# A new order of the calls between the first convolution and the layer loop, with ten products of zeros there in place of fifteen

**Profiler page.** One profiled execution on the slowest core, in us unless ns is written; L12 is line 12 of the kernel. 1 busy time (PEld: TensorE's weight loads), 2 busy tenths in 40 slices (PEclk: granted clock), 3 DMA queues, 4 the chain that ended last, 5 costly groups with the idle time before them and its releaser, 6 DMA issues.

```text
span 453.7 us, 10685 instructions; the slowest of 8 cores (447.5 to 453.7 us)
## 1 busy us (share of the span) xinstructions
PE 359.8 (79%) x3900; PEld 290.1 (64%) x3912; DVE 289.0 (64%) x751; ACT 257.0 (57%) x806; POOL 177.2 (39%) x187
## 2 busy tenths in 40 slices
PE   0041895789878586989898989898989898989887
PEld 0020745679677465867676768685858686868686
DVE  0777759354454845767676767575757575757562
ACT  4942212156663414576766767675858494949462
POOL 0009101624330141638472727272725353444400
PEclk9999998599989959999999999999999999999999
DMA  3999000000000600000060006000600060000000
GB/s 81 296 304 342 3 0 1 1 1 2 1 1 7 233 0 2 1 2 1 1 239 2 1 1 241 1 1 1 239 2 1 1 237 3 2 2 1 1 8 7
DMA packets 4327, 25.82 MB, mean 57 GB/s; under 512 B 971, under 2 KB 2228, under 8 KB 3252
## 3 DMA queue, kind: packets, MB, share of 16 engines
q1 hardware_dynamic: 4276, 25.14, 16.4%
HBM read 25.01 MB, written 0.13 MB: 55 GB/s over the span
## 4 chain that ended last, share of the span: by engine, by line
PE 30%; issue 23%; DVE 22%; ACT 18%; POOL 4%; DMA 1%; POOLq 0%; DVEq 0%; SPq 0%; ACTq 0%
ACT arena L1365 11%; PE pAB L1031 5%; PE pC L1084 5%; DVE arena L1680 4%; ACT arena L1358 3%; DVE pC L1695 2%; DVE pC L1693 2%; PE pD L1007 2%; PE pAB L925 2%; PE pAB L1025 2%; DVE rnT L1697 2%; DVE nm L1749 2%; PE pAB L1109 2%; PE pC L823 2%; PE pC L1077 2%
## 5 line engine op out<-in xcount | busy, mean ns | idle before, releaser
L656 POOL TENSOR_TENSOR arena<-arena,rsum 128x512 f32<-128x512 f32 x44 | 45.8, 1042 | 104.7 <-DVE rsum L1765 104.7
L1365 ACT ACTIVATE arena<-pAB,nm 128x128 f32<-128x128 f32 x192 | 68.6, 395 | 19.1 <-DVE nm L1749 19.1
L650 POOL TENSOR_TENSOR arena<-arena 128x512 f32<-128x512 f32 x48 | 60.1, 1273 | 18.4 <-DVE arena L1680 18.4
L1749 DVE TENSOR_REDUCE nm<-pAB 128x4 f32<-128x512 f32 x48 | 31.6, 683 | 37.8 <-PE pAB L1031 37.8
L1365 ACT ACTIVATION_READ_ACCUMULATOR arena<-pAB,nm 128x1 f32 x192 | 45.0, 234 | 0.0
L1327 ACT COPY arena<-pC 128x512 f32<-128x512 f32 x24 | 13.9, 578 | 52.0 <-PE pC L1084 52.0
L1680 DVE TENSOR_TENSOR arena<-pC,tables 128x1024 f32<-128x1024 f32 x26 | 30.7, 1220 | 6.1 <-ACT arena L1358 6.1
L763 PE MATMUL pAB<-ident_sb,XD 128*128 128x128 f32 x2 | 0.9, 447 | 38.2 <-DVE XD L176 28.8
L1077 PE MATMUL pC<-xsT,WL 128*128 128x128 f32 x208 | 26.6, 283 | 2.6 <-ACT xsT L1350 2.6
L1680 DVE TENSOR_TENSOR arena<-pD,tables 128x1024 f32<-128x1024 f32 x22 | 25.9, 1220 | 4.0 <-issue 3.4
L1120 PE MATMUL pAB<-ident_sb,arena 128*128 128x128 f32 x192 | 27.6, 276 | 0.5 <-POOL arena L656 0.3
(11 more groups left out here) (329 smaller groups left out, 897.0 us busy)
## 6 DMA issues: line engine op xcount, KB each, us to landing
WL<-w_l SPq DMA_DIRECT2D x6, 2624.0 KB, 11.5
arena<-mw SPq DMA_DIRECT2D x1, 2048.0 KB, 17.3
WL<-mw SPq DMA_DIRECT2D x1, 2048.0 KB, 22.3
W<-w SPq DMA_DIRECT2D x1, 972.0 KB
R<-r SPq DMA_DIRECT2D x1, 840.0 KB, 7.5
W<-w SPq DMA_DIRECT2D x1, 568.0 KB, 9.6
rope_sb<-rope SPq DMA_DIRECT2D x1, 384.0 KB
B<-l_b SPq DMA_DIRECT2D x1, 384.0 KB
```

Of the source, the lines that this page charges most:

```text
L650: pool.tensor_tensor(r[:, 4 * x + 1 + half, :], r[:, 4 * x + 1 + half, :], r[:, 4 * x + 3 * (1 - half), :], ALU.add).then_inc(done[f"{name ...
L656: pool.tensor_tensor(prob[:, in_group(g), :], prob[:, in_group(g), :], rsum[:, in_group(g)].unsqueeze(2).to_broadcast([T, 4, T]), ALU.mult ...
L1365: ins = act.activation(prob[:, h, :], group(g)[:, 128 * (h % 4):128 * (h % 4) + 128], ACT.Exp, bias=nm[:, h:h + 1], accum_out=psums[:, h:h ...
L1749: dve.tensor_reduce(nm[:, in_group(g)], chunks(group(g)), AX.X, ALU.max, negate=True).then_inc(done[f"neg{g}"], 1)
```

**Starting point.**

- time, median of 3 runs: 453.58 us (453.5 to 487.6)
- the profiled execution: its own time: 455.45 us
- its span on the slowest core, core 0: 453.7 us
- spans of cores 0 to 7: 453.7, 451.3, 449.6, 451.3, 449.3, 449.7, 447.5, 452.4 us
- busy on core 0: PE, DVE, ACT, POOL: 359.8, 289.0, 257.0, 177.2 us
- mean granted TensorE clock on core 0: 0.966

**Task.**

```python
# layer 0, attention part, of x (16, 128, 128) and ctx (16, 77, 96)
u  = film_in(layernorm(x), topk_attention(x, ctx))    # 4 heads, the 32 largest scores kept
y  = s4d(u)                                           # a long convolution: rfft * rfft -> irfft
y  = film_out(y) + ...;  y = y + gelu(layernorm(y) @ W1 + b1) @ W2 + b2
x  = x + tanh(g_xattn[0]) * layernorm(y)
# layer 0, feed-forward part: 8 experts, 2 per token
combine = one_hot(top2(x @ Wr + br)) * softmax_weights
x  = x + tanh(g_ffn[0]) * sum_e combine[:, e] * (gelu(x @ W1[e] + b1[e]) @ W2[e] + b2[e])
# layer 1, attention part: 16 heads over the context, then
x  = x + tanh(g_xattn[1]) * cross_attention(x, ctx)
# layer 1, feed-forward part: 6 blocks of local attention (16 heads of 64) and a gated MLP
for l in range(6): x = attn(x) + x; x = mlp(x) + x
```

**Patch.** No step's own work changes. The calls of the five engines between the first convolution and the loops stand in a new order, and the products of zeros are dealt out anew; `array_kept_busy` gets an argument that says what it waits for. Its other new argument, `at`, is not used.

- TensorE: 14 products of zeros ahead of `conv_forward(0)` as before, in one call; 6 in place of 12 between `conv_forward(1)` and `conv_back(1)`; then `context(0)` and 2 products ahead of `route_turned(0)`, where before `context(0)` and 3 products stood between `expert_up(0, 0)` and `route_logits(0)`; 2 new products between `values(0, 0)` and `x1_probs_turned(1, 0)`. Ten in all in place of fifteen. Several expert calls trade places.
- GpSimd: the two `layer_tables(0, x)` go from ahead of `f0_out_root(0)` to behind `x1_probs(0)`, and `context_spread(1)` behind them; other tables and turns move a few places.
- VectorE: `f0_out(1)` and `route_in(1)` come ahead of `expert_acc(0, 5)`; `x1_probs_out(0)` and `x1_out(0)` one expert later; `maxima(0, 2)` ahead of `x1_next_centre(1)`; queries and keys of unit 1 trade places.
- ScalarE: `f0_gelu(1)` and `context_out(0)` ahead of `expert_gelu(0, 2)`, and a few such trades.

```diff
@@ gpsimd
             x0_film_out(1)
-            layer_tables(0, 0)
-            layer_tables(0, 1)
             f0_out_root(0)
...
             x1_root(0)
+            x1_probs(0)
+            layer_tables(0, 0)
+            layer_tables(0, 1)
             context_spread(1)
-            layer_tables(1, 0)
-            x1_probs(0)
             x1_out_root(0)
             x1_root(1)
             turned(0, 1, 0)
             x1_probs(1)
-            turned(0, 1, 1)
             turned(0, 0, 1)
             turned(0, 0, 0)
+            layer_tables(1, 0)
+            turned(0, 1, 1)
...
+            turned(1, 0, 1)
+            turned(1, 1, 0)
             turned(1, 0, 0)
+            root_of_variance(0)
             turned(1, 1, 1)
-            turned(1, 1, 0)
-            turned(1, 0, 1)
-            root_of_variance(0)
+            layer_tables(1, 1)
             attended_kept(0)
-            layer_tables(1, 1)
@@ tensor
-            def array_kept_busy(k, n):
-
-                pe.wait_ge(A1b.sem, A1b.at("Q_out", B - 1))
+            kept_busy_after = ((A1b, "Q_out", B - 1), (V4r, "acc", 0), (V4r, "acc", 1), (A5o, "pT", 0), (A5o, "pT", 1))
+
+            def array_kept_busy(stage, at, n):
+
+                S, name, b = kept_busy_after[stage]
+                pe.wait_ge(S.sem, S.at(name, b))
...
-            array_kept_busy(2, 3)
-            array_kept_busy(0, 10)
-            array_kept_busy(3, 1)
+            array_kept_busy(0, 3, 14)
...
             conv_forward(1)
-            array_kept_busy(5, 8)
-            array_kept_busy(1, 4)
+            array_kept_busy(0, 0, 6)
             conv_back(1)
+            context(0)
+            array_kept_busy(0, 1, 2)
             route_turned(0)
             expert_up(0, 0)
-            context(0)
-            array_kept_busy(4, 3)
             route_logits(0)
             expert_up(0, 1)
             f0_turned(1)
+            expert_down(0, 0)
+            f0_up(1)
+            route_weights_turned(0)
             expert_up(0, 2)
-            expert_down(0, 0)
-            route_weights_turned(0)
-            f0_up(1)
...
             values(0, 0)
+            array_kept_busy(3, 2, 2)
             x1_probs_turned(1, 0)
@@ scalar
             route_weights_out(0)
-            expert_gelu(0, 2)
             f0_gelu(1)
             context_out(0)
+            expert_gelu(0, 2)
@@ vector
             expert_acc(0, 4)
-            expert_acc(0, 5)
             f0_out(1)
             route_in(1)
+            expert_acc(0, 5)
             route_centre(1)
...
+            maxima(0, 2)
             x1_next_centre(1)
-            maxima(0, 2)
```

More of the change, by code:

```diff
@@ L724, in _ @@
             probs(1, 0)
-            later_tables(0)
             probs(1, 3)
+            turned(2, 1, 1)
             turned(2, 0, 1)
             turned(2, 0, 0)
-            later_tables(1)
             turned(2, 1, 0)
             root_of_variance(1)
-            turned(2, 1, 1)
+            attended_kept(1)
             later_tables(2)
-            attended_kept(1)
             for h in range(3, UNITS + 2):
@@ L1229, in _ @@
             expert_down(0, 7)
+            expert_up(1, 0)
             route_logits(1)
-            expert_up(1, 0)
             expert_up(1, 1)
+            context(1)
             x1_turned(0)
+            x1_queries(0)
+            expert_up(1, 2)
+            x1_scores(0)
             expert_down(1, 0)
-            x1_queries(0)
-            context(1)
-            x1_scores(0)
             route_weights_turned(1)
-            expert_up(1, 2)
+            route_bias(1)
             expert_up(1, 3)
-            route_bias(1)
             expert_up(1, 4)
@@ L1245, in _ @@
             expert_up(1, 5)
+            expert_up(1, 6)
             expert_down(1, 3)
             x1_probs_turned(0, 0)
+            expert_down(1, 4)
             x1_probs_turned(0, 1)
-            expert_up(1, 6)
-            expert_down(1, 4)
+            expert_down(1, 5)
+            expert_up(1, 7)
             x1_outputs(0)
-            expert_up(1, 7)
             x1_projected(0)
-            expert_down(1, 5)
             expert_down(1, 6)
@@ L1257, in _ @@
             next_turned(0)
+            rows_of(0, 0, 0)
             rows_of(0, 0, 1)
-            rows_of(0, 0, 0)
             x1_turned(1)
@@ L1262, in _ @@
             x1_scores(1)
+            rows_of(0, 1, 1)
             rows_of(0, 1, 0)
-            rows_of(0, 1, 1)
             squares_summed(0)
             values(0, 0)
+            array_kept_busy(3, 2, 2)
             x1_probs_turned(1, 0)
@@ L1274, in _ @@
             next_turned(1)
+            rows_of(1, 0, 0)
             rows_of(1, 0, 1)
-            rows_of(1, 0, 0)
             rows_of(1, 1, 1)
@@ L1606, in _ @@
             x1_turned_out(0)
+            context_out(1)
             x1_queries_out(0)
-            context_out(1)
             expert_gelu(1, 1)
+            route_weights_out(1)
             expert_gelu(1, 2)
-            route_weights_out(1)
             exp_table(0)
@@ L1617, in _ @@
             x1_probs_out(0)
-            x1_attended_out(0)
             expert_gelu(1, 6)
             expert_gelu(1, 7)
+            x1_attended_out(0)
             x_out_turned(0)
@@ L1625, in _ @@
             squared(0, 0, 0)
+            squared(0, 1, 1)
             squared(0, 1, 0)
-            squared(0, 1, 1)
             x1_exp(1)
             values_out(0, 0)
+            values_out(0, 1)
             x1_probs_out(1)
-            values_out(0, 1)
             x1_attended_out(1)
@@ L2218, in _ @@
             f0_in(0)
+            f0_centre(0)
             x0_film_centre(1)
-            f0_centre(0)
             x0_film_biased(1)
@@ L2257, in _ @@
             expert_acc(1, 3)
+            expert_acc(1, 4)
             x1_probs_out(0)
-            expert_acc(1, 4)
+            expert_acc(1, 5)
             x1_out(0)
-            expert_acc(1, 5)
             x1_next_in(0)
@@ L2287, in _ @@
             sums_inverted(0, 0)
+            multiplied(1, 0, 1)
             multiplied(1, 0, 0)
             sums_inverted(0, 3)
-            multiplied(1, 0, 1)
             multiplied(1, 1, 1)
@@ L2295, in _ @@
             moments_out(0)
-            keys_normed(1)
+            queries_normed(1)
             normed(0)
             normed_out(0)
-            queries_normed(1)
+            keys_normed(1)
             for h in range(3, UNITS + 4):
```

4 lines of the change are left out of this document (3 added, 1 removed).

**Forecast.** The loops repeat the same 257 us, so the slowest core's start of scores(1) decides, delayed by call order and low clock. Order -1.1, early fall +1.5, late products -1.5 give -1.1: 452.5 us, range 450.0 to 454.8.

**Effect.** Change in run time: -0.37%.

The changed kernel's median is 451.93 us against 453.78 us for the kernel before in the same comparison (20 executions each). The ratio is 0.9963, 95% interval 0.9949 to 0.9977: 1.7 us gained, within 2%. Every ratio leaves out the few executions in which the cores of one die were slowed as a whole. The profiled execution took 451.82 us, its spans 449.9, 449.8, 448.8, 446.6, 447.1, 448.1, 448.2 and 448.6 us on cores 0 to 7.

The account below looks back on a forecast made before the run.

Parts of the forecast that it names:

- the two clock terms: (f), the early clock fall, taken at +1.5 us, and (g), the late products of zeros, taken at -1.5 us.
- (a): Around route_turned(0): context(0) and 2 products fill TensorE's 1.30 us idle; cost zero, covered by ScalarE's table load.
- (b): context_out(0) earlier on ScalarE: GpSimd's spread ends sooner, L2050 takes 0.3 for 1.01 us, expert_down(0, 4) comes 0.27 us sooner.
- (c): f0_out(1) ahead of expert_acc(0, 5) on VectorE: route_turned(1) no longer waits, -1.16 us with (b) in it.
- (d): Experts of sequence 1 up to next_turned(0): taken as 0, bounds -0.4 to +0.4 us.
- the 0.5 to 2 that the forecast named: Forecast wrong if, without dips, next_turned(0) comes under 0.5 or over 2 us sooner after route_turned(0).
- (e): Tables, turns and context_spread(1) moved on GpSimd, maxima(0, 2) earlier: zero; bounds +0.3 for turned(1, 1, 1), +0.5 for maxima.
- (f): With 6 products the clock falls early, around conv_back(1), on most cores: +1.5 us, bounds 0 and +2.3.
- (g): Two products ahead of x1_probs_turned(1, 0) fill TensorE's gap, clock recovers sooner: -1.5 us, bounds +0.1 and -2.8.
- The filler was worth more than the order: Rival: early clock fall costs +2.3, late products bring nothing; +1.2, 454.8 us; chance 0.2.
- Both clock terms well: Rival: early clock holds, (f) zero, and late products bring -2.5; -3.6 in all, 450.0 us; chance 0.2.
- The order does nothing, the dips are dealt anew: Rival: the -1.1 is absorbed, clock dips elsewhere set the slowest core; 453.6 us; chance 0.1.

Follow-up runs that it names:

- experiment 4: Kernel before with 6 in place of 12 products of zeros between conv_forward(1) and conv_back(1); ratio 1.0048 to the kernel before.
- experiment 8: Changed kernel with context(0) and its 2 products back behind expert_up(0, 0); one execution, no ratio; route_exp(0) 4.90 to 5.74 us behind route_turned(0).
- Experiment 5: Kernel before with f0_out(1) and route_in(1) ahead of expert_acc(0, 5) on VectorE; one execution, no ratio; 18.95 us between the two route_turned.
- experiment 7: Changed kernel with maxima(0, 2) behind x1_next_centre(1) again; one execution, no ratio; scores(0) to scores(1) 22.96 us where the clock held.
- experiment 1: Kernel before plus 2 products of zeros between values(0, 0) and x1_probs_turned(1, 0); ratio 0.9998 to the kernel before.
- experiment 2: Changed kernel without its 2 late products of zeros; ratio 0.9996 to the kernel before.
- experiment 10: Experiment 9 plus 14 products of zeros ahead of squares_summed(0) and 4 ahead of scores(0); ratio 0.9936 to the kernel before, 450.52 us.
- experiment 3: Changed kernel with 12 in place of 6 products of zeros between conv_forward(1) and conv_back(1); ratio 0.9955 to the kernel before.
- experiment 9: Experiment 3 with x1_next_centre(1) ahead of maxima(0, 2) and 5 products of zeros ahead of expert_up(1, 5); ratio 0.9955 to the kernel before.
- experiment 6: Kernel before with f0_gelu(1) and context_out(0) ahead of expert_gelu(0, 2) on ScalarE; one execution, no ratio; 19.51 us between the two route_turned.

**Why the prediction was right, and where it was wrong.**

The forecast was 452.5 with -1.1 us; measured were 451.93 and -1.7. The sign and the size came out, but not every term did. Some of the agreement is luck: the two clock terms, +1.5 and -1.5, cancel in the sum, and neither is what the slowest core pays in every execution. The first came on 2 cores of 8, the second alone brought the slowest core 0.25 us.

- **(a) `context(0)` and 2 products ahead of `route_turned(0)`: mis-sized.** "Cost zero" holds for the order: `route_turned(0)` came 5.47 us behind the first product, against 5.43 before. What the term missed is its effect on the clock. With 6 products and without this move the clock falls on every core (experiments 4 and 8); with it, on 6 of 24. I treated the 1.30 us as room that was to be had, not as one of the two gaps that bring the fall.
- **(b) and (c): right.** Predicted -1.16 together, measured -1.29 (19.85 to 18.56), -0.34 and -0.90 apart. L2050 went from 1.01 to 0.29 us as said.
- **(d) experts of sequence 1: right within its bounds.** Predicted 0, measured +0.09. Experiment 5 shows +0.35 for the trade on VectorE alone, so the rest of the new order seems to have won about 0.26 back. From `route_turned(0)` to `next_turned(0)` a core without dips became 1.20 us faster, within the 0.5 to 2 that the forecast named.
- **(e): right with the clock up, open otherwise.** There `maxima(0, 2)` costs nothing, and `scores(1)` waits for nothing on GpSimd; whether the trade brings the dip behind `scores(0)` more often is open (experiment 7). Without a dip `scores(0)` to `scores(1)` took 22.95, against 23.19 on core 6 before, whose clock held: 0.24 us gained that no term had.
- **(f) early fall: right in price, wrong in frequency.** Where it came it cost, against the 5.47 and 18.56 of the other cores, 0.16 + 1.34 = 1.5 us on core 0 and 0.77 + 1.07 = 1.8 on core 2; I had said 1.5. But I expected it "on most cores", and it came on 2 of 8, 6 of 24 with the two variants. The case that I took for a likeness, core 7 before, had idled ahead of `conv_back(1)` and behind it; the changed kernel idles only ahead of it (0.45 us are left behind it). This is (a)'s miss seen from the other side.
- **(g) late products: right in mechanism, smaller in result for a reason only half given.** On core 0 the stretch to `scores(0)` lost 2.76 us and the next gained 0.51: -2.25, predicted -1.5. Alone they brought 0.25 us on the slowest core and 0.6 on the mean (experiment 1), yet taking them out of the change cost about 0.9 on the slowest (experiment 2, whose executions are not of the same comparison as those of the change). By the ratios it is 1.5. These runs suggest that they are worth something only when the other falls are rarer too; the change with 12 products and without the late ones was not run.

On the profiled core 0, from before to after: the order 0.04 - 1.30 = -1.26, the early fall +1.50, `route_turned(1)` to `next_turned(0)` -0.04 (its dip ahead of `expert_up(1, 5)` was there before and after), the late products and what follows -2.25. That makes -2.05, as the marks say.

**The rivals.** "The filler was worth more than the order" named its condition: `route_exp(0)` more than 1.1 us later behind `conv_back(1)`. Core 0 met it (7.56 in place of 6.31, +1.25), and the time still fell, since its second half failed: the 3.75 us of waiting ahead of `squares_summed(0)` stayed, and the late products kept the low stretch short. Its reason was sound in part: once that wait was filled (experiment 10), no low stretch stood there on six of eight cores. Experiment 4 has its first half alone, at +2.2 us. "Both clock terms well" (450.0) has both its conditions in experiment 3, the clock held early and no long stretch, and still that took 0.9955 of the time before, about 451.7: the dips at `expert_up(1, 5)` and behind `scores(0)` remained. "The order does nothing, the dips are dealt anew" is wrong for the whole change but describes experiments 1 and 2: each gained on the average core (0.6 and 1.3 us) and left the slowest of eight within 0.4 us. The rows of one profile do not tell how often a dip comes; the spans of all executions do.

**What goes with the early fall.** The wait ahead of `conv_back(1)` alone does not sort the cores of the changed kernel: it was 1.02 and 1.34 us on cores 0 and 2, whose clock fell, and 1.66 to 1.75 on cores 1, 6 and 7, whose clock held. The record does show what goes with the fall: when the clock had come up from its low stretch in the convolutions, counted from the first product of zeros.

- With 12 products and `context(0)` behind: on all 9 cores with the fall it had come up within 0.6 us, on the 31 others after 1.1 us or more. Where it is up early the products end early, and TensorE waits 0.35 to 0.55 us ahead of `conv_back(1)`; on the others at most 0.05.
- With 6 products and `context(0)` ahead: the fall came on 5 cores where the clock had come up 1.0 to 1.9 us behind the first product, and on one at 2.75. It held on 8 cores at 0.2 to 0.8 us and on 10 at 2.0 to 3.4.

Core 7 before is of the first kind: its 24 matmuls of zeros took 2.89 us, where core 0 took 3.62.

```profile
88.51 2.89 PE L804 MATMUL pAB<-zeros 128*128 128x128 f32 x24
91.96 0.46 PE L856 MATMUL pC<-arena,W 128*128 128x128 f32 x2 [0.55 <-DVE arena L2023]
```

With 12 products and `context(0)` ahead (3, 9, 10) the clock had come up within 0.6 us on four cores as well, and it held on all four: like for like, the filled gap makes the difference. So the fall goes with where the program stands when the clock comes up, and not with the order of the calls alone. That is a pattern in the profiles; no run moved that moment on purpose.

**What stays open.** What decides when the clock comes up on a core. Counts of 6 in 24 and 9 in 40 are small, and experiments 5 to 8 are one execution each. The dip that remains behind `scores(0)` (174.02 to 177.44 on core 0) costs about 1 us (24.00 for 22.95); experiments 7 and 10 were aimed at it among other things, and it still came on 6 and on 5 of 8 cores.

**What to carry to other kernels.**

Where the slowest of eight cores counts, read a part's worth from the mean core and from the slowest over many executions: a dip of the clock that is removed on some cores shows in the time only once the others are rare as well. Fill TensorE's gaps with work that has to be done anyway (here `context(0)`) before spending products of zeros, and recount the filler ahead of such a gap at the low clock, since the work that moves in takes the slack that had hidden it. Put a VectorE step with two inputs where GpSimd is not moving large tiles.

**What the runs showed of the hardware.**

- The granted clock of a stretch without a change in it was 0.50 or 1.00 and nothing between, on all cores and in all profiles.
- After a dip the clock came back while TensorE was busy at the low clock: on core 0 of the changed kernel 6.80 us after 92.1 and 3.42 us after 156.95. In experiment 2 a gap of 0.68 us in a stretch at the low clock went with 10.24 us of it.
- A dip cost less than its length, and how much depended on where it stood: the one at `expert_up(1, 5)` 1.5 us, the early one 1.5 to 1.8 in the changed kernel, the long one of 10.2 us about 2.7 (15.74 against 13.04). A low stretch of 3.42 us behind `squares_summed(0)` cost nothing: with it the way to `scores(0)` was 13.03 us on core 0 of the changed kernel, and 13.04 on core 0 of experiment 10 with the clock up throughout. In experiment 4 the early fall cost up to 2.8 us between the two `route_turned`.
- An addition of two 128 x 128 float32 tiles on VectorE took 0.29 us alone and 1.00 to 1.01 beside GpSimd's product of 77 x 512.
